# Attention row maxima: one turning matmul, one copy and four DMAs in place of 16 matmuls and four casts

### What does this kernel compute?

```python
q, k, v = heads(q), heads(k), heads(v)              # 16 heads, 2048 x 32 each
attn = einsum('bhqd,bhkd->bhqk', q, k) / sqrt(32)
attn = where(causal, attn, -inf)
attn = softmax(attn, axis=-1)                       # needs the maximum of each query's row
y = einsum('bhqk,bhkd->bhqd', attn, v)
```

### What was edited?

VectorE writes the maxima in head-major order, so that one matmul against the identity turns all 16 columns into 16 rows of 128 on partitions 0 to 15. ScalarE copies these rows to SBUF in one instruction. One step later, between the exponentials of its first and second head, ScalarE issues four DMAs, one for each head, which move four rows of 128 into one row of 512 on partition 96 of the stack. The first scores of a chunk wait for the DMAs instead of the casts; the PSUM bank is free after the copy.

```diff
@@ -518,6 +518,7 @@
         max_part = sb("max_part", [P, TC * HG, NC])
         row_max = sb("row_max", [P, TC * HG])
         max16 = sb("max16", [P, TC * HG], F16)
+        rows16 = sb("rows16", [HG * TC, P], F16)
         sums_sb = sb("sums_sb", [P, C])
         recip = sb("recip", [P, C])
         y = sb("y", [P, 2, C])
@@ -558,6 +559,7 @@
         max16_done = sem("max16_done")
         sc_ready = sem("sc_ready")
         rows_read = sem("rows_read")
+        rows_loaded = sem("rows_loaded")
         prob_ready = sem("prob_ready")
         step_done = sem("step_done")
         y_copied = sem("y_copied")
@@ -735,11 +737,16 @@
 
                 def rows(s, c):
 
+                    n = ROW_ORDER.index((s, c))
                     act.wait_ge(sc_ready, u * NENTRY + entry[0] + 2)
-                    for j in range(HG):
-                        nc.scalar.copy(q_st[s % 2][ROWM:ROWM + 1, j, c * C:(c + 1) * C],
-                                       sc_ps[entry[0] % BR][j * HD:j * HD + 1, :]).then_inc(rows_read, 1)
+                    act.wait_ge(rows_loaded, u * (64 * 2 * NC) + 64 * n)
+                    nc.scalar.copy(rows16[:, :], sc_ps[entry[0] % BR][0:HG * TC, 0:P]).then_inc(rows_read, 1)
                     entry[0] += 1
+
+                def send_rows(s, c):
+
+                    act.wait_ge(rows_read, u * (2 * NC) + ROW_ORDER.index((s, c)) + 1)
+                    row_out(s, c)
 
                 def copy_out(s, c):
 
@@ -756,6 +763,9 @@
 
                 for at, (s, c, k) in enumerate(ROUND):
                     for j in range(HG):
+                        if j == 1 and at:
+                            for row in ROWS_AT[at - 1]:
+                                send_rows(*row)
 
                         act.wait_ge(sc_ready, u * NENTRY + entry[0] + 2)
                         if j == 0:
@@ -771,11 +781,19 @@
                 copy_out(1, NC - 1)
 
 
+            def row_out(s, c):
+                for j in range(HG):
+                    act.dma_start(q_st[s % 2][ROWM:ROWM + 1, j, c * C:(c + 1) * C],
+                                  rows16[j * TC:(j + 1) * TC, :]).then_inc(rows_loaded, 16)
+
             act.wait_ge(sc_ready, 1)
-            for j in range(HG):
-                nc.scalar.copy(q_st[0][ROWM:ROWM + 1, j, 0:C], sc_ps[0][j * HD:j * HD + 1, :]).then_inc(rows_read, 1)
+            nc.scalar.copy(rows16[:, :], sc_ps[0][0:HG * TC, 0:P]).then_inc(rows_read, 1)
+            act.wait_ge(rows_read, 1)
+            row_out(0, 0)
             with act.Fori(0, NG // 2) as u:
                 round_(u)
+
+            act.wait_ge(rows_loaded, 64 * (NG // 2 * 2 * NC + 1))
 
         @block.vector
         def _(dve):
@@ -809,7 +827,7 @@
                 chunks = 0
                 for n, (s, c, t, j, b) in enumerate(todo):
                     dve.wait_ge(mx_ready, units_before + n + 1)
-                    nc.vector.reduce_max(max_part[:, t * HG + j, b:b + 1],
+                    nc.vector.reduce_max(max_part[:, j * TC + t, b:b + 1],
                                          mx_ps[mx_bank[0] % XR][:, 0:bank_width(c, t, b)], X).then_inc(mx_free, 1)
                     mx_bank[0] += 1
                     if (t, j, b) == (TC - 1, HG - 1, c):
@@ -879,12 +897,8 @@
 
             def row_scores(bank):
 
-                for j in range(HG):
-                    for t in range(TC):
-                        last = nc.tensor.matmul(sc_ps[bank][j * HD:j * HD + 1, t * P:(t + 1) * P],
-                                                max16[:, t * HG + j:t * HG + j + 1], keep["ident16"][:, :],
-                                                start=True, stop=True, tile_position=(0, j * HD))
-                last.then_inc(sc_ready, 1)
+                nc.tensor.matmul(sc_ps[bank][0:HG * TC, 0:P], max16[:, :], keep["ident16"][:, :],
+                                 start=True, stop=True, tile_position=(0, 0)).then_inc(sc_ready, 1)
 
             def round_(u):
                 unit = [0]
@@ -920,7 +934,7 @@
                     n = len(readers)
                     wait_free()
                     copies[0] += 1
-                    readers.append((rows_read, HG * 2 * NC, HG + HG * copies[0]))
+                    readers.append((rows_read, 2 * NC, 1 + copies[0]))
                     row_scores(n % BR)
 
                 def scores(s, c, k, heads):
@@ -931,7 +945,7 @@
                         wait_free()
                         if k == 0 and j == 0:
 
-                            pe.wait_ge(rows_read, u * (HG * 2 * NC) + HG * (ROW_ORDER.index((s, c)) + 1))
+                            pe.wait_ge(rows_loaded, u * (64 * 2 * NC) + 64 * (ROW_ORDER.index((s, c)) + 1))
                         exps[0] += 1
                         readers.append((prob_ready, HG * 2 * NSTEP, exps[0] + 1))
                         last = nc.tensor.matmul(sc_ps[n % BR][:, a:C], k_st[s][0:ROWM + 1, j, k * P:(k + 1) * P],
```

### What did one profiled run look like?

One profiled execution on the slowest core, in us unless ns is written; L12 is line 12 of the kernel. 1 busy time (PEld: TensorE's weight loads), 2 busy tenths in 40 slices (PEclk: granted clock), 3 DMA queues, 4 the chain that ended last, 5 costly groups with the idle time before them and its releaser, 6 DMA issues. The chain is left out here.

```text
span 1257.8 us, 21665 instructions
## 1 busy us (share of the span) xinstructions
PE 1113.3 (89%) x6842; PEld 514.7 (41%) x6842; DVE 893.2 (71%) x1520; ACT 559.5 (44%) x1054; POOL 265.6 (21%) x249
## 2 busy tenths in 40 slices
PE   1999986999999999899999999955899799799896
PEld 1777772333323332233323333214455365365453
DVE  6555576787769866488776886536877877877864
ACT  3122210555656556555565656620424524525533
POOL 4000002100222101000032111101243443343354
PEclk8999995899999999999999999978999999999999
DMA  7323248330114401033021430004101011010000
GB/s 260 133 109 108 76 159 188 74 89 10 50 47 105 113 13 33 28 88 77 1 67 41 109 99 25 21 11 166 67 1 34 25 44 34 8 58 0 0 34 34
DMA packets 46057, 83.02 MB, mean 66 GB/s; under 512 B 3586, under 2 KB 23554, under 8 KB 45826
## 3 DMA queue, kind: packets, MB, share of 16 engines
q1 hardware_dynamic: 36452, 50.66, 14.1%
q0 software_dynamic: 5328, 21.11, 5.5%
q10 hardware_dynamic: 4176, 9.97, 2.3%
HBM read 57.86 MB, written 23.86 MB: 65 GB/s over the span
## 5 line engine op out<-in xcount | busy, mean ns | idle before, releaser
L812 DVE TENSOR_REDUCE max_part<-mx_ps 128x1 f32<-128x512 f32 (+3 forms) x684 | 388.3, 599 | 156.1 <-PE mx_ps L873 83.0
L763 ACT ACTIVATE prob<-sc_ps 128x512 f32<-128x512 f32 (+3 forms) x640 | 306.0, 533 | 246.0 <-PE sc_ps L937 139.4
L873 PE MATMUL mx_ps<-k_st,q_st 96*128 96x512 f16 (+3 forms) x684 | 237.9, 365 | 24.5 <-DMA q_st<-qk_parts 12.9
L1396 DVE SCALAR_TENSOR_TENSOR gu<-d_ps,sc,gu 128x512 f32<-128x512 f32 x264 | 190.9, 747 | 66.3 <-PE d_ps L1530 62.8
L937 PE MATMUL sc_ps<-q_st,k_st 97*128 97x512 f16 (+3 forms) x640 | 182.7, 352 | 8.9 <-issue 3.5
L873 PEld LDWEIGHTS mx_ps<-k_st,q_st 96*128 96x128 f16 x684 | 63.7, 98 | 293.7 <-DVE max_part L812 241.2
L956 PE MATMUL y_ps<-prob,v_g 128*32 128x512 f32 (+3 forms) x1280 | 151.0, 544 | 0.8 <-ACT y L752 0.5
L968 PE MATMUL sum_ps<-prob,ones 128*32 128x512 f32 (+3 forms) x1280 | 149.9, 539 | 0.0
L1245 ACT ACTIVATE gu<-a_ps,sc 128x512 f32<-128x512 f32 x88 | 60.5, 688 | 159.0 <-PE a_ps L1530 133.2
L1529 PE MATMUL d_ps<-h_hi_c,w_gu 128*128 128x512 f16 x264 | 102.4, 388 | 23.5 <-DVE gu L1396 22.7
L1544 PE MATMUL acc_ps<-w_dn,h_hi 128*128 128x512 f32 x176 | 97.2, 552 | 4.3 <-POOL h_lo L1197 4.3
(11 more groups left out here) (150 smaller groups left out, 1469.0 us busy)
## 6 DMA issues: line engine op xcount, KB each, us to landing
packed<-in_packed POOLq DMA_DIRECT2D x24, 352.0 KB, 3.4
qk_parts<-qs SPq DMA_DIRECT2D x32, 256.0 KB, 2.1
mod_w<-in_wmod ACTq DMA_DIRECT2D x6, 1024.0 KB, 6.8
k_st<-qk_parts SPq DMA_DIRECT2D x12, 512.0 KB, 5.0
q_st<-qk_parts SPq DMA_DIRECT2D x12, 512.0 KB, 5.0
v_g<-v_rows SPq DMA_DIRECT2D x5, 1024.0 KB, 5.5
xs<-in_x SPq DMA_DIRECT2D x4, 1024.0 KB, 6.9
v_rows<-vf SPq DMA_DIRECT2D x16, 256.0 KB, 2.1
```

Source lines behind the costliest of these rows:

```text
L763: nc.scalar.activation(prob[:, at % PR, j, lo(c, k):C], sc_ps[entry[0] % BR][:, lo(c, k):C], ACT.Exp).then_inc(prob_ready, 1)
L812: nc.vector.reduce_max(max_part[:, t * HG + j, b:b + 1], mx_ps[mx_bank[0] % XR][:, 0:bank_width(c, t, b)], X).then_inc(mx_free, 1)
L873: last = nc.tensor.matmul(mx_ps[bank][:, 0:w], q_st[s % 2][0:ROWM, j, q0:q0 + P], k_st[s % 2][0:ROWM, j, b * C:b * C + w], start=True, sto ...
L1396: nc.vector.scalar_tensor_tensor(out=gu[:, o % 2, s, :], in0=d_ps[n % DB][:, :], scalar=sc_gu[:, s * IT + o, k:k + 1], in1=gu[:, o % 2, s, :],
```

### How fast was the old version?

| | before |
|---|---|
| measured time, median of 3 | 1259.6 us (1259.1 to 1259.67) |
| profiled execution, its own time | 1259.33 us |
| its span | 1257.8 us |
| TensorE matmuls busy | 1113.3 us (89%) |
| VectorE busy | 893.2 us (71%) |
| ScalarE busy | 559.5 us (44%) |
| the 272 matmuls of the row maxima (line 884), busy | 7.4 us |
| the 64 casts of line 740, busy | 36.9 us |

### Did it help?

Slower: a run takes 1.1% more time than it did.

The kernel became slower: median 1273.24 us (1266.37 to 1280.12, 6 runs) against 1259.63 us (1258.79 to 1260.7, 6 runs), a ratio of 1.0107, 95% interval 1.0066 to 1.0148. The spread is new as well: 13.75 us between the fastest and the slowest run, against 1.91 us before.

A forecast was written before the change was run, and what follows sets the result against it. TensorE was taken to set the pace in attention, so only its time and waits ending on it count. Terms -4.2 + 1.1 + 2.4 = -0.7 us gave 1259.0 us, range 1255 to 1262.6.

The forecast's parts named there:

- the price of the tight places: First scores of chunk 2, first stack, and chunk 3, second stack, each round: 0.6 us lost at each of four, 2.4 us.
- The sum: Attention as a whole: gain, loss at the start and tight places, -4.2 + 1.1 + 2.4 = -0.7 us, nearly nothing.
- The issue: Sending the rows by DMA: each issue holds its queue for 0.32 us, four issues per chunk.
- the landing: Arrival of the rows in the stack: 2.0 us after issue, as for the smallest DMA of the trace.
- The distance at chunk 2: First stack: sums start at 266.49, first scores at 270.97; only one short step to hide the DMA.
- the 3.3 us of the forecast: Sending a chunk's rows: four issues of 0.32 us each and a landing 2.0 us after issue.
- The way to the other side: Small DMAs queue behind stack loads, each of four tight places costs 2 us, making 1263 us; slower was given 0.20.
- The start: Start of attention: copy, four issues and landing make about 3.6 us against 2.5 us for the casts, 1.1 us lost.
- The gain: TensorE in attention: 2.9 us from cheaper turning matmuls and 1.3 us of waits for casts, about 4.2 us.
- The other 2.9 us: TensorE's queue: one matmul of about 0.05 us replaces 0.22 us of small matmuls, 17 chunks at 0.17 us.

### Why was the prediction wrong?

The forecast was 1259.0 us, almost no change; measured was 1273.24 us. The mechanism of the loss was seen ahead, but its terms were too small and one part was left out.

- **The main cause.** The first scores of a chunk wait for the landing of the rows of maxima, which now go through DMAs, and the plan sends the rows of two chunks in each round only one short step ahead. TensorE stood 1.55, 1.59, 2.28 and 1.55 us at these four places, chunk 2 of the first stack and chunk 3 of the second in each of two rounds. With the rows planned one step earlier, and every matmul, copy and issue of the change kept, the four waits are gone and the kernel takes 1260.43 us, against 1260.67 us for the kernel before with the same plan. That removes the loss within the uncertainty of the runs.
- **The step that failed: the price of the tight places.** The sum took 0.6 us for each of the four, 2.4 us in all. The waits alone were 6.97 us (1.55 + 1.59 + 2.28 + 1.55), and the stretches around them, each from the matmul that turns these rows to the next such matmul, lost 4.06, 3.29, 4.80 and 3.30 us, 15.45 us in all, in the execution of 1280.12 us. In a second execution, of 1271.75 us, they were 6.36 and 8.59 us. Three sizes were off.
  - The issue was priced at 0.32 us by a row of SyncE's queue; on ScalarE's queue it took 0.58 us as a rule, and four took 2.46 us in place of 1.3.
  - The large load beside the rows at chunk 2 was seen, but the landing was still priced at 2.0 us, that of the smallest DMA in the trace before. The forecast had the rows there 5.0 us after the start of the sums of exponentials that follow the turning matmul; it became 276.23 - 270.37 = 5.86 us. With one DMA in place of four a wait of about 1 us stayed at this place.
  - The distance at chunk 2 was taken for chunk 3 as well. In the changed kernel TensorE was ready for the first scores 4.32 us after the turning matmul at chunk 2, but 3.36 us after it at chunk 3. No load ran there, the rows were there 477.51 - 473.96 = 3.55 us after the first issue began, near the 3.3 us of the forecast, and TensorE still waited 1.59 us. With one DMA in place of four this wait vanished, and the kernel took 1261.32 us.
- **The part left out is TensorE's clock.** The sum priced a wait at its length. After a wait of 1.59 us the granted clock fell to 0.50 in one execution, and the stretch lost 3.29 us; in another execution of the same kernel it stayed at 1.00, and the stretch lost 0.58 us. That is less than the wait, since a wait of 0.64 us for the casts and 0.21 us of the turning matmuls went away in the same stretch. The spread of the changed kernel, 1266.37 to 1280.12 us, goes with it: of two profiled executions the one of 1280.12 us had a fall after all four waits, the one of 1271.75 us after two. What decides in which execution the clock falls stays open. The Trainium skill, "TensorE: Matmul & The Clock Gate", section "What's actually happening", calls the throttled clock the default state, which activity releases. The falls after a stand agree with that; no run here shows why the same stand did not always bring one.
- **The way to the other side** had been named: small DMAs queue behind the stack loads and each tight place costs 2 us, 1263 us in all. By the forecast's own terms that sum is -4.2 + 1.1 + 8.0 = 4.9 us, so 1264.5 us; either lies above the stated range, and the measured time lies above both. The mechanism holds for chunk 2 and not for chunk 3. With one DMA for each chunk, rows issued 0.47 us behind a load of 512 KB landed after 3.65 us; at chunk 3, with no load beside them, they landed after 1.75 us. The Trainium skill, "DMA: Bandwidth & Descriptors", section "Issuing engines are not separate DMA queues", says that DMAs of different issuing engines share the same engines; the 3.65 us beside the load agree.
- **The start** was forecast 1.1 us slower. The wait grew from 2.5 to 4.40 us, and the stretch by 1.60 us; here too the issues were sized too small, four in 3.02 us, since with a single DMA the wait is 2.52 us, that of the casts.
- **The gain** of 4.2 us is mostly not there. The 1.3 us of waits for the casts went away, inside the stretches that lost more. The other 2.9 us were to come from 17 turns on TensorE, and each does save it 0.21 us (the sums follow after 0.01 us in place of 0.22 us); but stretches of 153 us with four such turns and no wait for rows became only 0.11 to 0.35 us shorter in two executions, where four times 0.21 us would be 0.84 us. In these stretches TensorE's waits for VectorE's reductions of the maxima grew from 2.6 to 3.2 us, which is about what is missing; no run tests this. The casts' 2.38 us on ScalarE were slack, as forecast: 2.46 us of issues in their place cost nothing that the times show once nobody waited for the landing.

### What carries over to other kernels?

A copy that becomes a DMA changes from a busy time to a latency, and the latency has to be set against the distance between producer and first consumer at the tightest place of the plan, not against the average one. Work that distance out for each tight place by itself. Price the issue by a row of the queue that will do it and, if there is one, of the same kind of transfer; count the issues one behind the other, and look for a large load issued just ahead. Where TensorE sets the pace, a new wait of 1.5 us can cost twice its length or more when its clock falls behind it: behind a wait of 1.55 us one stretch lost 4.06 us here. Moving the producer one step earlier, or one DMA in place of four, took most of the loss away.

### What did the runs show of the hardware that was not expected?

- An issue took 0.32 us on SyncE's queue for a load of 512 KB. On ScalarE's it took 0.58 us for four rows of 256 bytes and 0.61 us for four rows of 1024 bytes; the first of the attention took 1.18 us. The queue alone is not shown as the cause: on ScalarE's queue three loads at the start of the kernel before were issued in 0.40 to 0.45 us each, and others took up to 1.76 us.
- A DMA of four rows of 1024 bytes landed 1.75 us after its issue began with no load beside it, and 3.65 us after it when a load of 512 KB had been issued 0.47 us earlier.
- The same stand of TensorE of 1.59 us, in two executions of one program, was followed by a granted clock of 0.50 for over 4 us in one and of 1.00 in the other; so a median of a kernel with such waits needs more runs than one without.
